# A recommendation tower on one core: the last block of samples gathered, multiplied and sent through the layers in two parts of 32

**Profile.** The page is one execution under the profiler, slowest core; times in us unless marked ns, Lnnn a source line. Parts: engine busy times, 40 slices in busy tenths (PEclk is TensorE's granted clock), DMA queues, the critical chain, the costliest instruction groups (busy, mean ns, idle before and its releaser), DMA issues.

```text
span 621.2 us, 25435 instructions
## 1 busy us (share of the span) xinstructions
PE 537.6 (87%) x11712; PEld 480.0 (77%) x11712; DVE 278.7 (45%) x604; ACT 210.2 (34%) x392; POOL 432.1 (70%) x463
## 2 busy tenths in 40 slices
PE   0448998998999998989798898989899898988796
PEld 0235796988889897979698797979788787968786
DVE  2003844736273744555553625455553535261403
ACT  1223333433333432343343332333433332332112
POOL 6775677777777777777777777777777777777200
PEclk9999998999999998999999999989999999997857
DMA  5597543443434343434444343434344333333100
GB/s 147 191 235 218 138 136 105 114 120 108 126 106 127 107 125 108 122 112 120 112 114 117 109 122 112 121 109 124 108 115 116 111 105 109 109 108 109 45 1 3
DMA packets 26413, 72.13 MB, mean 116 GB/s; under 512 B 8426, under 2 KB 9338, under 8 KB 25680
## 3 DMA queue, kind: packets, MB, share of 16 engines
q0 software_dynamic: 21888, 59.80, 34.9%
q1 hardware_dynamic: 4420, 10.72, 5.6%
HBM read 70.48 MB, written 0.01 MB: 113 GB/s over the span
## 4 chain that ended last, share of the span: by engine, by line
PE 67%; POOL 12%; DMA 11%; issue 7%; ACT 1%; DVE 1%; SPq 0%; ACTq 0%
PE ps_l L275 16%; PE ps_turn L214 15%; POOL rows L201 12%; PE ps_gram L261 11%; DMA rows<-in_table,index 10%; PE ps_pick L243 8%; PE ps_pick L245 7%; PE ps_l L288 2%; PE ps_l L229 1%; PE ps_pick L229 1%; PE ps_l L309 1%; PE ps_ids L309 1%; PE ps_l L295 1%; DVE pairs L506 1%; PE ps_l L330 1%
## 5 line engine op out<-in xcount | busy, mean ns | idle before, releaser
L201 POOL DMA_INDIRECT rows<-in_table,index x456 | 431.3, 946 | 146.8 <-issue 116.4
L506 DVE COPY pairs<-ps_gram 32x112 f32<-32x112 f32 (+1 forms) x504 | 188.7, 374 | 149.6 <-PE ps_gram L261 143.1
L399 ACT COPY cols<-ps_turn 128x512 f32<-128x512 f32 x228 | 132.4, 590 | 352.8 <-PE ps_turn L214 352.4
L214 PE MATMUL ps_turn<-identity,rows 128*128 128x128 f32 x912 | 150.0, 294 | 50.9 <-DMA rows<-in_table,index 50.4
L214 PEld LDWEIGHTS ps_turn<-identity,rows 128*128 128x128 f32 x912 | 104.5, 147 | 67.7 <-DMA rows<-in_table,index 47.0
L261 PE MATMUL ps_gram<-cols 128*32 128x32 f32 x8192 | 113.9, 202 | 24.6 <-issue 21.9
L261 PEld LDWEIGHTS ps_gram<-cols 128*32 128x32 f32 x8192 | 94.0, 112 | 51.4 <-issue 44.7
L243 PE MATMUL ps_pick<-one_hot,table_hi 125*128 125x256 f32 x448 | 115.3, 295 | 0.4 <-ACT stage L415 0.4
L494 DVE TENSOR_TENSOR one_hot<-ps_ids,row_number 125x2048 fp32r<-125x2048 f32 x28 | 63.9, 2281 | 114.1 <-ACT ps_ids L411 114.0
L275 PE MATMUL ps_l<-pairs,w_sb 128*128 128x128 f32 x960 | 112.1, 279 | 0.0
L275 PEld LDWEIGHTS ps_l<-pairs,w_sb 128*128 128x128 f32 x960 | 110.7, 195 | 0.2 <-issue 0.2
(11 more groups left out here) (57 smaller groups left out, 134.6 us busy)
## 6 DMA issues: line engine op xcount, KB each, us to landing
rows<-in_table,index POOLq DMA_INDIRECT x456
pick_id<-in_pick_ids SPq DMA_DIRECT2D x14, 250.0 KB
w_sb<-in_w_t SPq DMA_DIRECT2D x1, 2048.0 KB
cols<-in_tbl SPq DMA_DIRECT2D x2, 1000.0 KB
stage<-in_tbl SPq DMA_DIRECT2D x2, 1000.0 KB
w_sb<-in_W_top SPq DMA_DIRECT2D x1, 512.0 KB, 27.3
pairs<-in_dense_t SPq DMA_DIRECT2D x16, 8.0 KB
scores<-score SPq DMA_DIRECT2D x16, 0.5 KB
```

The source lines that it names most:

```text
L201: pool.indirect_dma_start(out=rows[x % ROWS][:, k, :], out_offset=None, in_=table, in_offset=bass.IndirectOffsetOnAxis(ap=index[:, t, SUBS ...
L214: last = pe.transpose(ps_turn[x % TURNS][:, h, SPG * k:SPG * (k + 1), :], rows[x % ROWS][:, k, h * P:(h + 1) * P], identity[:, :])
L399: act.copy(cols[t % COLS][:, :, :, FPU * u:FPU * (u + 1)], ps_turn[x % TURNS][:, :, :, :]).then_inc(cols_ready, 1)
L506: last = dve.tensor_copy(pairs[n % 2][N_FIELDS * q:N_FIELDS * (q + 1), c0:KC, TQ * j + FQ * u:TQ * j + FQ * (u + 1)] .rearrange("p c g -> ...
```

**Timings so far.**

| | before |
|---|---|
| median of 3 runs (lowest to highest) | 623.14 us (623.11 to 624.46) |
| profiled execution: its time, its span | 623.0 us, 621.2 us |
| TensorE matmul busy | 537.6 us (87%) |
| TensorE weight load busy | 480.0 us (77%) |
| VectorE busy | 278.7 us (45%) |
| ScalarE busy | 210.2 us (34%) |
| GpSimd busy | 432.1 us (70%) |
| mean granted TensorE clock | 0.964 |

**Task.**

```python
e = stack([tbl_f[ids[:, f]] for f in range(32)], axis=1)      # [2048, 32, 256]
dots = einsum('bnd,bmd->bnm', e, e)[:, iu, ju]                # pairs i < j: 496
h = concatenate([dots, dense_ctx], axis=1)                    # 512
h = maximum(h @ W_top1 + b_top1, 0)                           # 512 -> 512
h = maximum(h @ W_top2 + b_top2, 0)                           # 512 -> 256
y = h @ W_top3                                                # 256 -> 1
```

**Modification.** The last block is gathered in another order: its first seven transfers bring the first 32 samples of all seven units, the last seven the other 32. A unit then holds two such transfers, which ScalarE moves to `cols` with two copies. Each half of the block has its own products (`half_gram`) and its own regrouping, shared between VectorE and ScalarE; so are the regroupings of the two blocks before. The last tile's layers take 96 samples (`early`) and then the last 32 (`late`), both in the form with four column groups; the untiled products of `first_half_layer1` are gone. The first layer of the last tile but one is cut in two and stands two units and one unit earlier.

```diff
+    EARLY = 3 * N_FIELDS // 4
+    LATE = N_FIELDS - EARLY
+    def last_gathers(v):
+        return [((2 * v + k) // UNITS, (2 * v + k) % UNITS) for k in range(SUBS)]
...
+                        i = SUBS * u + k
+                        if t == BLOCKS - 1:
+                            s, f = last_gathers(u)[k]
+                            i = SUBS * f + s
...
+            def half_gram(half):
+                b = BLOCKS - 1
+                pe.wait_ge(cols_ready, unit(b, UNITS // 2) + 1 if half == 0 else unit(BLOCKS, 0))
+                if half == 0:
+                    pe.wait_ge(picks_placed, b - BPG + 1)
+                else:
+                    pe.wait_ge(late_pairs_ready, 2)
+                pe.wait_ge(pairs_ready, b - 1 + half)
+                for g in range(FQ // 2 * half, FQ // 2 * (half + 1)):
+                    for h in range(HALVES):
+                        for j in range(QUAD):
+                            x = cols[b % COLS][:, h, QUAD * g + j, :]
+                            last = pe.matmul(ps_gram[(b + half) % 2][N_FIELDS * j:N_FIELDS * (j + 1), g, :],
+                                             x, x, start=(h == 0), stop=(h == HALVES - 1))
+                last.then_inc(half_gram_done, 1)
...
+            def tiled_layer1(out, samples, m0, m1):
+                for m in range(m0, m1):
                     for c in range(KC):
                         for j in range(QUAD):
                             p0 = N_FIELDS * j
+                            last = pe.matmul(out[m][p0:p0 + N_FIELDS, :],
+                                             w1_sb[:, c, m * P + p0:m * P + p0 + N_FIELDS],
+                                             samples(pairs[(TILES - 1) % 2][:, c, :]),
+                                             start=(c == 0), stop=(c == KC - 1))
...
+            def early_layer1(m0, m1):
+                if m0 == 0:
+                    pe.wait_ge(half_pairs_ready, 2)
...
+            def last_layer1():
+                pe.wait_ge(half_pairs_ready, 4)
+                tiled_layer1(ps_last_l1, late, 0, M1C)
...
-                    if t == BLOCKS - 2 and u == 5:
-                        layer1(TILES - 2)
-                    if t == BLOCKS - 1 and u == 2:
-                        layer2(TILES - 2)
-                    if t == BLOCKS - 1 and u == 4:
-                        first_half_layer1(0)
-                    if t == BLOCKS - 1 and u == 5:
-                        layer3(TILES - 2)
-                        first_half_layer1(2)
-            gram(BLOCKS - 1, 0, FQ)
-            first_half_layer2()
-            second_half_layer1()
-            second_half_layer2()
+                    if t == BLOCKS - 2:
+                        if u == 3:
+                            layer1(TILES - 2, 0, M1C // 2)
+                        if u == 4:
+                            layer1(TILES - 2, M1C // 2, M1C)
+                    if t == BLOCKS - 1:
+                        if u == 2:
+                            layer2(TILES - 2)
+                        if u == 3:
+                            layer3(TILES - 2)
+                        if u == 4:
+                            half_gram(0)
+                        if u == 5:
+                            early_layer1(0, M1C // 2)
+            half_gram(1)
+            early_layer1(M1C // 2, M1C)
+            last_layer1()
+            early_layer2()
+            last_layer2()
             last_layer3()
...
# ScalarE, among its copies of the transposes
+                    if t == BLOCKS - 2 and u == 1:
+                        regroup_upper(BLOCKS - 3)
+                    if t == BLOCKS - 2 and u == 6:
                         relu1(TILES - 2)
+                    if t == BLOCKS - 1 and u == 1:
+                        regroup_upper(BLOCKS - 2)
+                    if t == BLOCKS - 1 and u == 4:
+                        regroup_half_upper(0)
+            regroup_half_upper(1)
```

More of the change, by code:

```diff
@@ L103, in dlrm_tower @@
         ps_pick = pb("ps_pick", [P, HALVES, GROUP])
-        ps_ids = pb("ps_ids", [P, GROUP])
+        ps_wide = pb("ps_wide", [P, 2 * GROUP])
+        ps_ids = ps_wide[:, 0:GROUP]
         ps_late = ps_pick[:, :, :].rearrange("p h s -> p (h s)")
@@ L107, in dlrm_tower @@
         ps_late_l3 = ps_late[0:1, 2 * P:3 * P]
-        ps_last_l1 = [ps_l1[:, 0, :], ps_l1[:, 1, :], ps_ids[:, 0:P], ps_ids[:, P:2 * P]]
         ps_last_l3 = ps_late[0:1, 3 * P:4 * P]
+        ps_flat = [ps_turn[k][:, :, :, :].rearrange("p h s f -> p (h s f)") for k in range(TURNS)]
+        ps_early_l1 = [ps_l1[:, 0, 0:QUAD * EARLY], ps_l1[:, 1, 0:QUAD * EARLY],
+                       ps_ids[:, 0:QUAD * EARLY], ps_ids[:, P:P + QUAD * EARLY]]
+        ps_last_l1 = [ps_flat[m // 2][:, P * (m % 2):P * (m % 2) + QUAD * LATE] for m in range(M1C)]
+        ps_last_l2 = [ps_flat[2][:, P * m:P * m + QUAD * LATE] for m in range(M2C)]
         ps_low = [ps_l1[0:VP, :, :].rearrange("p m b -> p (m b)"), ps_pick[0:VP, :, :].rearrange("p h s -> p (h s)")]
@@ L126, in dlrm_tower @@
         stage_ready, picks_placed = sem("stage_ready"), sem("picks_placed")
-        last_pairs_ready = sem("last_pairs_ready")
+        late_pairs_ready = sem("late_pairs_ready")
+        half_gram_done, half_pairs_ready = sem("half_gram_done"), sem("half_pairs_ready")
         last_hidden1_ready = sem("last_hidden1_ready")
@@ L132, in dlrm_tower, with early, late, by_quad @@
         stored = [sem(f"stored{p}") for p in range(2)]
+        def early(x):
+            return x.rearrange("p (j r) -> p j r", j=QUAD)[:, :, 0:EARLY]
+        def late(x):
+            return x.rearrange("p (j r) -> p j r", j=QUAD)[:, :, EARLY:N_FIELDS]
+        def by_quad(x):
+            return x.rearrange("p (j r) -> p j r", j=QUAD)
         block = ctx.enter_context(nc.Block())
@@ L200, in _ @@
                     for k in range(SUBS):
+                        i = SUBS * u + k
+                        if t == BLOCKS - 1:
+                            s, f = last_gathers(u)[k]
+                            i = SUBS * f + s
                         pool.indirect_dma_start(
                             out=rows[x % ROWS][:, k, :], out_offset=None, in_=table,
-                            in_offset=bass.IndirectOffsetOnAxis(ap=index[:, t, SUBS * u + k:SUBS * u + k + 1], axis=0),
+                            in_offset=bass.IndirectOffsetOnAxis(ap=index[:, t, i:i + 1], axis=0),
                         ).then_inc(gathered[x % ROWS], 16)
@@ L264, in gram, with layer1 @@
                     last.then_inc(gram_done, 1)
[L266 to L270, removed]
-                else:
-                    pe.wait_ge(score_ready, n)
-                for m in range(M1C):
+            def half_gram(half):
[3 more added lines that the diff above has]
+                    pe.wait_ge(picks_placed, b - BPG + 1)
+                else:
+                    pe.wait_ge(late_pairs_ready, 2)
[7 more added lines that the diff above has]
+                last.then_inc(half_gram_done, 1)
+            def layer1(n, m0=0, m1=M1C):
+                if m0 == 0:
+                    pe.wait_ge(pairs_ready, 2 * (n + 1))
+                    pe.wait_ge(dense_loaded[n % 2], 16 * (n // 2 + 1))
+                    if n == 0:
+                        pe.wait_ge(w1_loaded, 16)
+                    else:
+                        pe.wait_ge(score_ready, n)
+                    if n == TILES - 2:
+                        pe.wait_ge(late_pairs_ready, 1)
+                for m in range(m0, m1):
                     for c in range(KC):
@@ L276, in layer1 @@
                                          start=(c == 0), stop=(c == KC - 1))
-                last.then_inc(l1_done, 1)
+                if m1 == M1C:
+                    last.then_inc(l1_done, 1)
             def layer2(n):
@@ L287, in layer2 @@
                     for c in range(M1C):
-                        last = pe.matmul(ps_late_l2[m] if n == TILES - 2 else ps_l1[:, m, :], w2_sb[:, c, m * P:(m + 1) * P],
-                                         hidden1[:, c, :], start=(c == 0), stop=(c == M1C - 1))
+                        last = pe.matmul(ps_late_l2[m] if n == TILES - 2 else ps_l1[:, m, :],
+                                         w2_sb[:, c, m * P:(m + 1) * P], hidden1[:, c, :],
+                                         start=(c == 0), stop=(c == M1C - 1))
                 last.then_inc(l2_done, 1)
@@ L329, in second_half_layer1, with tiled_layer2 @@
                             p0 = N_FIELDS * j
-                            last = pe.matmul(ps_last_l1[m][p0:p0 + N_FIELDS, BLOCK:P],
-                                             w1_sb[:, c, m * P + p0:m * P + p0 + N_FIELDS], last_pairs(c, 1),
+                            last = pe.matmul(out[m][p0:p0 + N_FIELDS, :],
+                                             w1_sb[:, c, m * P + p0:m * P + p0 + N_FIELDS],
+                                             samples(pairs[(TILES - 1) % 2][:, c, :]),
                                              start=(c == 0), stop=(c == KC - 1))
```

(120 more changed lines are left out.)

**Effect.** New time over old: 0.9844, so faster.

| | before | after |
|---|---|---|
| median of 4 runs (lowest to highest) | 623.12 us (622.49 to 624.46) | 613.91 us (611.34 to 615.21) |
| profiled execution: its time, its span | 623.0 us, 621.2 us | 615.05 us, 613.3 us |
| mean granted TensorE clock | 0.964 | 0.986 |

The ratio to the time before is 0.9844 (95% interval 0.9804 to 0.9884): 9.2 us faster, with a range of runs twice as wide as before. The profiled execution of the changed kernel, 615.05 us, is one of its two slower ones.

What follows compares the result with a forecast made beforehand. It took the tail after the last gather to be bound by TensorE and its handovers at a clock of 0.50, gathers keeping their pace. Savings less losses came to about 8 us, giving 615 us, range 610 to 620.

Steps and rivals of the forecast that it cites:

- All at the low clock: Tail after the last gather: every term priced at a granted TensorE clock of 0.50, half of full speed.
- The tiled form saves 3 us on the first part of the first layer (14.1 to 11): Last tile's first layer: 64 untiled samples take 14.1 us, 96 tiled ones 5.5 us per half of outputs, 11 in all.
- Half of the block's products leaves the path: 2.5 us: Last block's products, on the path from 601.82 to 606.91 us: half of them leaves it, 2.5 us saved.
- ScalarE's regrouping hides behind the early layer: 3.5 us: ScalarE's regrouping, 606.91 to 610.48 us, hides behind the second half of the early layer: 3.5 us saved.
- The third layer and a set of transposes leave the stretch: 1.8 us: Tail: the third layer of the tile before and one set of transposes leave it, near 1.8 us saved.
- The early layer starts at 587.3 us, 3 us lost: Early layer waits for the first half's products and regrouping: start about 587.3 instead of 584.39 us, 3 us lost.
- The first layer of the last samples shrinks from 6 us to 4.5: Last part of the last tile's first layer: 6 us to some 4.5 with 32 columns, 1.5 us saved.
- Copies and ScalarE's queue cost 1.5 us: Tail: split copies and ScalarE's queue of regroupings between them cost perhaps 1.5 us more.
- The way to be slower: ScalarE stalls TensorE by 3 us at each of four handovers: ScalarE's in-order copies and regroupings stall TensorE: 12 us lost against 8 saved, some 627 us; chance of slower 0.04.

**Why the predicted time came true and its reason did not.**

The main cause of the 9.2 us is the granted clock of TensorE in the tail. In the kernel before, TensorE stood still for 2.91 us, waiting for VectorE's regrouping of the last block but one (6.06 us, 16 copies), and then ran the untiled first layer of 64 samples, 64 matmul records, at a clock of 0.50: 14.2 us. With that one regrouping shared between VectorE and ScalarE, and no other part of the change, the layer began at the same time, the standstill ahead of it was 0.37 us, the clock through it 1.00, and the same products took 7.55 us; the kernel took 614.05 us against 622.44, and the whole change took 613.91. The tiled form alone also kept the clock at 1.00 through that layer, behind the same standstill of 2.91 us, and gave 616.07 us. Each of the two alone suffices, so they don't add up: together they gave 612.16 us. The changed kernel isn't free of the low clock: its tail has 10.2 us of it, where the tail before had 27.3 us.

What takes the clock down is not settled. In the trace before it was 0.50 behind 2.91 us of standstill, but the wait alone doesn't decide: the tiled products behind the same wait ran at 1.00. Whether their form did that, or the moment of the standstill, which ended 0.9 us later there, no run tells: none moved the standstill alone. Behind other standstills of the tails, of 1.8 to 2.7 us, the clock fell in some cases and not in others: ahead of the early layer's first 128 products it was 1.84 us in the changed kernel, with 0.50 from 587.3 us on, and 1.85 us in the run with a quarter of the late layer, where the same products ran at 1.00 (2.85 us instead of 4.50). Why the untiled products of 64 columns stayed at 0.50 for 14 us, with TensorE busy throughout, is open too.

The prediction was 615 us, and 613.91 came. Its sum said 8 us saved, and the two spans differ by 7.9; that it comes so near is luck in part, for its terms were off both ways, and the premise that they were priced on failed:

- **"All at the low clock."** This is the step that failed. The prediction took the clock of 0.50 from the rows before and priced both kernels at it, as if it were given. With one regrouping shared it was 1.00 through the very products that had run at 0.50. In the changed kernel the early layer's first half was partly at 0.50 (4.5 us, where 5.5 were predicted), its second half at 1.00 (2.8 us and a stall of 1.9).
- **The tiled form saves 3 us on the first part of the first layer (14.1 to 11).** It went from 14.1 to 9.2 us, of which 1.9 are a stall. But not for the tiled form: with the untiled products back in the changed kernel they took 9.25 us, and the kernel 611.42 us, no slower than with the tiled ones.
- **Half of the block's products leaves the path: 2.5 us.** That stretch, with the copy ahead of it, did shrink, from 5.7 to 2.0 us; 1.4 us of the difference is a standstill within the products before. Yet with the gathers in the old order and both halves of the products ahead of the early layer the kernel took 612.96 us, no slower. There the early layer starts 10.2 us behind the issue of the last transfer instead of 8.5, but it no longer has half of the products behind it: what the new order wins ahead of the layer it pays back later.
- **ScalarE's regrouping hides behind the early layer: 3.5 us.** Right: its 3.57 us left the chain. **The third layer and a set of transposes leave the stretch: 1.8 us.** Right: 2.1 us. **The early layer starts at 587.3 us, 3 us lost.** Nearly: 586.59 us, 2.2 us lost.
- **The first layer of the last samples shrinks from 6 us to 4.5.** It took 6.4 us, for half as many samples. Not the products: they run in 2.7 us, and 3.7 us are stalls.
- **Copies and ScalarE's queue cost 1.5 us.** The second half's products waited 0.7 us for ScalarE's copies. What came instead, and stood in no term, are 6.9 us of standstills that go with packets of instructions, and 3.4 us for a second layer (5.1 us from the end of the first layer, 1.7 before), 1.3 of them one of these standstills: its early part had run behind ScalarE's regrouping before and is now on the path, at a clock of 0.50.
- **The way to be slower: ScalarE stalls TensorE by 3 us at each of four handovers.** Four stalls did come, of 0.9 to 2.7 us, but ScalarE isn't what they go with. With three quarters of the late layer left out, 1.9 us of work, the kernel took 607.38 us, 6.5 less, and 2.9 of the 6.9 us of stalls were left; each of the four ended 2.5 to 3.1 us behind the start of a slice of the profile in which a packet of instructions came.

The terms balance by the traces: the first part of the first layer 4.9 us less, transposes and third layer 2.1, copy and products 3.7, regrouping 3.6; the late layer 0.4 more, the second layer 3.4, the end 0.35, the later start 2.2; in all 7.9 us between the two spans. This is an account of where the time went, not of the cause: with the clock kept up through its first layer, the old tail does as well.

**What to carry to other kernels.**

Before pricing a tail at the clock that its rows show, ask what TensorE did just before the clock fell: here a wait of 2.9 us came with a low clock that cost some 7 us, and eight copies moved to an engine with time to spare took both away (8.4 us). Cutting products into narrower ones multiplies the instructions (32 products into 128 here); in a tail like this one, where 128 narrow products ran in 1.28 us and the packets of some 254 instructions came 3.55 to 4.00 us apart, price them by packets and not by columns. When a change has several parts, run each alone: here the shared regrouping alone gave all of the gain, and the order of the gathers, and the tiled form beside the shared regrouping, nothing that could be measured beside runs that differ by 3 to 6 us.

**What the runs showed of the hardware.**

- TensorE's instructions came in packets of some 254, if all of that queue are its own (16.4 KB each: 1.54 MB in 94, for 11952 products and as many weight loads), and of the seven packets behind 580 us four went with a stall of TensorE of 0.9 to 2.7 us. Around 128 products of 32 columns, which ran in 1.28 us, there was a stall at both ends. The products of all blocks but the last show 23.6 us of such idle time over the whole kernel; that it has the same cause was not tried. Why four of the seven packets and not the other three was not shown; the four stalls come to 6.9 us in the last 27.
- The granted clock stayed at 0.50 from 585 to 600 us while TensorE was busy for every microsecond of it, mostly with untiled products of 64 columns. Being busy by the profile did not bring it back. The same products ran at 1.00 where the standstill ahead of them was 0.37 us.
- The times spread more with the change: 622.49 to 624.46 us before, 611.34 to 615.21 after, 611.79 to 617.46 with the shared regrouping alone. The mean granted clock doesn't sort them: of the four runs after, the fastest (611.34 us) had the lowest, 0.975, and the slowest (615.21 us) 0.989.
